# A masked GRU on eight cores: fewer dummy matmuls at the start, another order around the first turns, the output bias as one row, and later gathers

### Which function is being tuned?

```python
def _masked_gru_last_state(item_seq, emb, W, U, b_i, b_r):
    x = emb[item_seq]                        # 512 sequences, 200 items each, D = 128
    mask = item_seq != 0
    def step(h, inp):
        x_t, m_t = inp
        mx = x_t @ W + b_i
        mh = h @ U + b_r
        z = jax.nn.sigmoid(mx[:, :D] + mh[:, :D])
        r = jax.nn.sigmoid(mx[:, D:2 * D] + mh[:, D:2 * D])
        hh = jnp.tanh(mx[:, 2 * D:] + r * mh[:, 2 * D:])
        h_new = z * h + (1.0 - z) * hh
        return jnp.where(m_t[:, None], h_new, h)
    # 200 steps, one after the other
logits = h_last @ Wout + bout                # 100 classes
return jax.nn.softmax(logits, axis=-1)
```

### What does the change do?

- The output bias is loaded into one partition instead of being broadcast to 128; the product that puts it into the logits takes a row of ones (filled by VectorE) in place of columns of the identity.
- The second batch of dummies is 2 products instead of 10.
- The pins of the first two tiles follow the first turn instead of preceding it; in step 1 the turn of tile 2 precedes the three projections of tile 1.
- The fourth gather waits for the second half's reset sigmoid of step 0 instead of for the first turn. Gathers from the fifth on wait for zh of their step instead of for the second scan of that step. The fifth to eighth also wait for the gather four before them.

```diff
-WARM_SECOND = 10
+WARM_SECOND = 2
...
-        bout_sb = sb("bout_sb", [P, CLASSES])
+        bout_sb = sb("bout_sb", [1, CLASSES])
+        ones_row = sb("ones_row", [1, SEQS])
...
-            sp.dma_start(bout_sb[:, :], bout.partition_broadcast(P)).then_inc(s_out_params, 16)
+            sp.dma_start(bout_sb[:, :], bout).then_inc(s_out_params, 16)
...
             for q in range(TILES):
                 if q >= GATHERS:
                     pool.wait_ge(s_x[q % GATHERS], q // GATHERS * 16)
+                elif q >= SINGLES:
+                    pool.wait_ge(s_x[q - SINGLES], 16)
                 if q == AT_ONCE:
-                    pool.wait_ge(s_turned, 1)
+                    pool.wait_ge(s_r_second, 1)
                 elif q >= SINGLES:
-                    pool.wait_ge(s_pre, HALVES * (gather_after(q) + 1))
+                    pool.wait_ge(s_shares, SHARES * gather_after(q) + 1)
...
             keep_warm(WARM_SECOND)
+            turn(0)
             open_banks(0)
-            turn(0)
             pe.wait_ge(s_W, 16)
...
                 elif t == 1:
+                    turn(2)
                     pe.wait_ge(s_r_second, t + 1)
                     project_tile(r_bank, 1, 1)
                     pe.wait_ge(s_z, t + 1)
                     project_tile(z_bank, 1, 0)
                     pe.wait_ge(s_pre, HALVES * (t + 1))
                     project_tile(c_bank, 1, 2)
-                    turn(2)
...
             pe.wait_ge(s_out_params, 32)
+            pe.wait_ge(s_ones, 2)
             pe.wait_ge(s_tanh, HALVES * STEPS)
             pe.wait_ge(s_shares, SHARES * STEPS)
-            pe.matmul(logits, ident[:, 0:SEQS], bout_sb[:, :], start=True, stop=False, skip_group_check=True)
+            pe.matmul(logits, ones_row[:, :], bout_sb[:, :], start=True, stop=False, skip_group_check=True)
...
+            dve.memset(ones_row[:, :], 1.0).then_inc(s_ones, 1)
             dve.memset(gated[:, :], 0.0).then_inc(s_gated, 1)
```

### What did one profiled run look like?

How to read it: one execution, slowest core, us unless ns; L and a number is a source line. 1 busy time by engine, 2 the same in 40 slices (tenths; PEclk the granted TensorE clock), 3 DMA queues, 4 the chain that set the end, 5 groups by cost and what they waited for, 6 DMA issues and landing times.

```text
span 330.8 us, 10616 instructions; the slowest of 8 cores (328.0 to 330.8 us)
## 1 busy us (share of the span) xinstructions
PE 318.3 (96%) x3746; PEld 210.7 (64%) x3746; DVE 230.3 (70%) x1418; ACT 245.5 (74%) x1207; POOL 95.9 (29%) x110
## 2 busy tenths in 40 slices
PE   8899999999999999999999999999999999999994
PEld 5766666666666666666666666666666666666662
DVE  2566777677777777677767777777767776777764
ACT  4577777777777777777777777777777777777764
POOL 5423323233232232332323323223233232332200
PEclk9999999999999999999999999999999999999999
DMA  4100010000000000001000000000000000100000
GB/s 90 34 20 24 18 27 19 24 26 20 27 21 22 26 19 26 25 18 27 19 26 24 19 27 20 24 26 18 26 25 18 26 18 27 28 16 26 19 2 4
DMA packets 4197, 7.82 MB, mean 24 GB/s; under 512 B 2288, under 2 KB 2544, under 8 KB 4144
## 3 DMA queue, kind: packets, MB, share of 16 engines
q0 software_dynamic: 3200, 6.56, 7.3%
q1 hardware_dynamic: 800, 0.57, 0.9%
q10 hardware_dynamic: 144, 0.00, 0.0%
HBM read 7.10 MB, written 0.03 MB: 22 GB/s over the span
## 4 chain that ended last, share of the span: by engine, by line
PE 81%; DVE 10%; ACT 5%; issue 2%; DMA 1%; ACTq 0%; DVEq 0%
PE bank L310 50%; PE bank L297 27%; DVE bank L494 5%; ACT gated L429 4%; PE bank L312 3%; DVE bank L497 3%; DVE zh L503 2%; DMA items_sb<-items 1%; PE bank L305 0%; ACT L451 0%; ACT bank L419 0%; ACT z L432 0%; ACT bank L418 0%; ACT bank L420 0%; ACT bank L435 0%
## 5 line engine op out<-in xcount | busy, mean ns | idle before, releaser
L266 POOL DMA_INDIRECT x<-emb,row x100 | 94.5, 945 | 213.5 <-DVE bank L497 206.3
L494 DVE TENSOR_TENSOR_SCAN bank<-gated,bank 128x64 f32<-128x64 f32 x200 | 59.1, 296 | 93.9 <-ACT gated L429 93.5
L297 PE MATMUL bank<-xT,W_sb 128*128 128x256 f32 x288 | 100.7, 431 | 0.0
L429 ACT ACTIVATE gated<-bank 128x32 f32<-128x32 f32 x200 | 40.3, 201 | 65.6 <-PE bank L312 64.9
L310 PE MATMUL bank<-h,U_sb 128*64 128x64 f32 x796 | 88.6, 234 | 0.0
L312 PE MATMUL bank<-h,U_sb 128*64 128x64 f32 x796 | 88.6, 234 | 0.0
L310 PEld LDWEIGHTS bank<-zh,U_sb 128*64 128x64 f32 x398 | 38.0, 134 | 68.0 <-DVE zh L503 34.7
L507 DVE SCALAR_TENSOR_TENSOR nzc<-z,bank 128x32 f32<-128x32 f32 x398 | 72.9, 189 | 0.0
L435 ACT ACTIVATE bank<-bank 128x32 f32<-128x32 f32 x398 | 71.7, 183 | 0.2 <-DVE bank L494 0.2
L310 PE MATMUL bank<-zh,U_sb 128*64 128x64 f32 x398 | 65.4, 246 | 6.5 <-DVE zh L503 1.5
L312 PE MATMUL bank<-zh,U_sb 128*64 128x64 f32 x398 | 65.4, 246 | 0.0
(11 more groups left out here) (56 smaller groups left out, 249.8 us busy)
## 6 DMA issues: line engine op xcount, KB each, us to landing
x<-emb,row POOLq DMA_INDIRECT x100, 2.5
W_sb<-W SPq DMA_DIRECT2D x1, 192.0 KB, 3.8
U_sb<-U SPq DMA_DIRECT2D x1, 192.0 KB
items_sb<-items SPq DMA_DIRECT2D x1, 50.0 KB, 2.0
Wout_sb<-Wout SPq DMA_DIRECT2D x1, 50.0 KB
bout_sb<-bout SPq DMA_DIRECT2D x1, 50.0 KB
probs_out<-probs SPq DMA_DIRECT2D x1, 25.0 KB, 1.8
both<-b_both ACTq DMA_DIRECT2D x1, 3.0 KB, 2.1
```

Of the source, the lines that this page charges most:

```text
L266: pool.indirect_dma_start(x[:, q, :], None, emb, bass.IndirectOffsetOnAxis(row[:, q:q + 1], 0)).then_inc(s_x[q % GATHERS], 16)
L297: return pe.matmul(cols, gate(W_sb, n), xT[g % 2][:, :], start=False, stop=False, skip_group_check=True)
L429: act.activation(half(r, 0), half(step_cols(r_bank, t), 0), ACT.Sigmoid).then_inc(s_r_and_share, 1)
L494: dve.tensor_tensor_scan(scanned(t, 0), pairs(gated, 0), pairs(cand_step(t), 0), 0.0, ALU.mult, ALU.add).then_inc(s_pre, 1)
```

### What were the times without the change?

| | before |
|---|---|
| median of 3 runs | 332.33 us (332.26 to 333.55) |
| profiled execution, its own time | 332.62 us |
| its span (core 3, the slowest) | 330.8 us |
| spans of cores 0 to 3 / 4 to 7, median | 329.9 / 328.2 us |
| granted clock, cores 0 to 3 / 4 to 7 | 0.998 / 0.998 |
| busy: PE, DVE, ACT, POOL | 96%, 70%, 74%, 29% |
| chain that ended last: PE, DVE, ACT | 81%, 10%, 5% |
| first candidate scan starts at | 9.14 us |

### What happened to the run time?

Change in run time: -0.32%.

| | before | after |
|---|---|---|
| median | 332.49 us (332.23 to 335.05) | 331.44 us (331.00 to 332.71) |
| ratio, 95% interval | 1 | 0.9968 [0.9956, 0.9979] |
| profiled execution, its own time | 332.62 us | 332.07 us |
| its span, slowest core | 330.8 us (core 3) | 330.3 us (core 5) |
| spans of cores 0 to 3 / 4 to 7, median | 329.9 / 328.2 us | 328.0 / 328.7 us |

The kernel became 0.32% faster, about 1.05 us, with an interval of 0.7 to 1.5 us. That is inside the predicted range and inside "within 0.5%", and more than twice the 0.45 us of the sum. The last line of the table holds the question: cores 0 to 3 gained 1.9 us, cores 4 to 7 lost 0.5.

A forecast was written before the change was run, and what follows sets the result against it. The prediction took the kernel as a serial recurrence of 200 steps over TensorE, ScalarE and VectorE. About 0.15 + 0.1 + 0.2 = 0.45 us less than 332.33 gave 331.9 us, range 331.0 to 333.0.

The forecast's parts named there:

- within 0.5%: Whole kernel: the outcome class of a time within 0.5% of the kernel before, given a chance of 0.85.
- the sum: Whole kernel: savings at the start and in step 1 added up, about 0.15 + 0.1 + 0.2 = 0.45 us less.
- Most of the dummies' time turns into waiting: Before step 0: eight dummies fewer, at most 1.4 us, nearly all becoming idle time until the first gather's DMA.
- The bias traffic is worth 0.1 to 0.3 us: Before step 0: 50 KB less bias traffic competes with the first gather, estimated at 0.1 to 0.3 us.
- The pins behind the turn are worth 0.0 to 0.3 us: Before step 0: pins moved behind the first turn, under ScalarE's copy, save 0.0 to 0.3 us.
- The turn of tile 2 is worth 0.2 us: Step 1: this turn takes 0.27 us, about 0.2 on the path; ahead of the projections it falls into a wait.
- Moving the gathers' issue has nothing to give back: All steps: gathers cost the steps nothing and their data is wanted ten steps later, so nothing was counted.
- The way to slower: First steps: fewer dummies and 1 us idle make TensorE fast some steps late on one core, about 334.0 us; slower 0.07.

The follow-up runs named there:

- second comparison: The whole change run again, and without GpSimd's waits, beside the kernel before on the same chip: whole change 331.68 against 333.44 us, ratio 0.9963; without the waits 332.89 us.
- first comparison: The whole change against the kernel before, as first measured: 331.44 against 332.49 us, ratio 0.9968.

### Why the time came inside the range but the sum was less than half of the gain

**Main cause of the outcome.** The kernel got about 1.05 us faster (332.49 to 331.44, ratio 0.9968 [0.9956, 0.9979]), in the first 20 us: the later steps took 304.3 us before and 304.4 after, in the median of the eight cores. On one of the two dies, and only there, signals of TensorE come late in the first steps, each behind the issue of a gather on GpSimd. That die sets the time, in 82 of 84 executions of the kernel before. Its four cores took 11.0 to 11.3 us for the first six steps before and, three of four, 10.4 to 10.5 after; the other die took 9.8 and 9.7. In a second comparison the whole change took 1.40 us off the late die's median span and 0.65 off the other's. Without the new waits of GpSimd it took 0.65 to 0.70 off the other die and nothing off the late one, and the time was 332.89 us instead of 331.68. So about half of the gain is an earlier start with a shorter step 1, and whether it reaches the end depends on when the gathers are issued. The other half is fewer late signals on the late die. Neither comes alone: each of the four parts by itself left the time as it was (ratios 0.9992 to 1.0004).

**"Most of the dummies' time turns into waiting": right.** Alone, eight dummies fewer gave a ratio of 0.9996 [0.9970, 1.0021] and a first scan (VectorE's first work of step 0) at 9.12 us instead of 9.15.

**"The bias traffic is worth 0.1 to 0.3 us": mis-sized.** The sum took 0.1, the low end, without a reason. With one row the first gather landed 0.47 us earlier (at 7.03 instead of 7.50 us) than beside the broadcast of 128 pieces of 400 bytes. Its way from issue to landing was shorter by more, 2.91 instead of 3.84 us, but it was also issued 0.50 us later. 50 KB is little, but it came in small pieces: the page before had 2288 packets under 512 bytes, that after 2146. The Trainium skill, page "DMA: Bandwidth & Descriptors", "Specifications", names 512 bytes as the least transfer at full rate, which fits; the runs show the earlier landing, not its mechanism.

**"The pins behind the turn are worth 0.0 to 0.3 us": next to nothing was left of the 0.15.** In the second trace of the whole change the dummies end 0.3 us or more ahead of the first turn on seven of the eight cores, so two pins of 0.27 us would have fitted into the wait for the gather.

**Terms that were added although they act on one another.** The first turn starts when both the dummies are over and the gather has landed. Bias alone let the gather land early while the dummies still ran (medians over eight cores: last dummy starts at 7.26 us, first turn 7.48). Dummies alone ended them early while the gather was still out (6.05 and 7.58). Together they put the turn at 7.0 to 7.2 us, and the first scan at 8.73 and 8.51 us in the two traces of the whole change, against 9.15 before: 0.4 to 0.6 us, where the sum had 0.25. A sum over parts can't show that; a maximum of two can.

**"The turn of tile 2 is worth 0.2 us": right in kind, too large.** Step 1 went from 1.87 to 1.76 us on the cores with neither late signals nor a fallen clock, 0.11 us.

**"Moving the gathers' issue has nothing to give back": wrong, and the step that failed.** The sum counted nothing for it. Taken out of the whole change, GpSimd's new waits cost 1.2 us (332.89 instead of 331.68) and the late die's whole gain; the late die's span was 329.0 to 329.55 us in 11 of 12 executions with them and 330.2 to 331.05 in all 13 without. Alone they moved the late signals to other steps and left the time (0.9998 [0.9965, 1.0031]). The nothing was argued from late steps, 1.58 us apart with and without gathers, and from data wanted ten steps later. The first is true. The second is too large, as the rows of the fourth gather, issued at 8.22 us on core 3, are turned at 13.69, in step 3; but no turn behind the first waited for its gather there. Both miss what a gather's issue does to the signals of the first steps. The trace of before already held the sign: on core 3 steps 1 and 2 took 2.38 and 2.14 us, on core 7 they took 1.87 and 1.59, and dies of 329.9 and 328.2 us at the same granted clock had to differ somewhere.

**The way to slower: real, but not on enough cores.** With eight dummies fewer alone, core 3 sat idle for 1.54 us and its granted clock was 0.50 from 8.17 to 11.60 us, the six projections taking 1.62 instead of 0.91 us. In 11 of 12 executions some core's mean clock was below 0.9945 (8 of 34 before, on the same chip). With the whole change it was 4 of 12 (11 of 21 before, on that chip), and 5 of 22 in the first comparison, so the whole change shows no more of it than the kernel before. Without GpSimd's waits it was 7 of 13 (11 of 21 before). On a third chip the kernels with two dummies stood out: 7 of 12 with the fourth gather's wait put back and 7 of 11 with the later ones', against 6 of 29 before and 1 of 11 with the ten dummies put back. In the trace with the fourth gather put back the idle stretch ahead of the fall was itself a late signal (1.25 us in step 0). The slower case did not become the likely one, as forecast.

**What stays open.** Why TensorE's signals are late on one die, and which die it is, isn't settled. It was cores 0 to 3 in ten traces and cores 4 to 7 in one, and with the same program cores 0 to 3 in a second comparison. The trace of a late core also holds fewer semaphore records (4,717 to 4,879 against 5,318 to 5,358), so the recording may have a part in it; no run was made that could tell. That the gathers' waits decide how much is lost is shown by the run without them; that it is a gather's issue which holds a signal up is argued from the times in the traces. Nor is there an exact rule for the delay: single gathers fit 1.4 us behind the issue, pairs 2.1 behind the first, but the three in a row gave a step of 3.2 us.

**The time inside the range.** The upper ends of the terms, 0.3 + 0.3 + 0.2, make 0.8 us. The 1.05 us lie inside the range by the room that it left beyond them and not by a mechanism that was named, so that is luck.

### What carries over to other kernels?

Where a step starts on the later of two arrivals, price the parts of a change together: one alone may show nothing, and both together half a microsecond. Before costing an edit from the slowest core, lay the first steps of a core of each die side by side; a step that is longer on one die at the same clock has a wait that the other does not, and moving work on an idle-looking engine can add or remove it. Judge a change by the median span of each die as well as by the slowest core, where one fallen clock hides a microsecond. Load a bias that one product can spread as one row, not as a broadcast, while a gather on the path is in flight.

### What did the runs show of the hardware?

- With the 400-byte bias broadcast to 128 partitions, the first gather of 64 KB landed at 7.50 us; with the bias as one row it landed at 7.03, although issued 0.50 us later.
- On one die TensorE's signals came 0.4 to 0.6 us late, about 1.4 us behind the issue of a single gather on GpSimd, while the products' records went on; with three gathers in a row a step took 3.2 us instead of 1.76.
- The granted clock fell to 0.50 from 8.17 to 11.60 us, behind an idle stretch of 1.54 us, although TensorE had run at full clock since 4.76 us. In another run it was 0.50 from 12.70 to 16.10 us, behind an idle stretch of 1.25 us.
